# Attention's 32 steps written out, with another order of query chunks for each group of heads

## The edit

The loop is gone: the 32 steps are written out, and with them all counts that semaphores are compared with are constants. The first group keeps the order of chunks 0 to 7; each of the other three has its own, in which small chunks stand between large ones, and the last step of all is chunk 3. No maxima are made beyond the last step (`ahead`, `upto`). The keys and values of the next group are loaded in steps 1 to 4 of each group. The weights of the first expert, loaded twice before (in step 4 of either turn), are loaded once, in step 20. The second count of the routing follows the maxima of step 5 instead of step 4. In chunk 0 of the first group two of the four rows of blocks are paired instead of one.

```diff
-COUNT_AT = (2, 4)
+COUNT_AT = (2, 5)
+ORDER = ((0, 1, 2, 3, 4, 5, 6, 7), (0, 7, 1, 6, 2, 5, 3, 4), (4, 3, 5, 2, 6, 1, 7, 0), (7, 0, 6, 1, 5, 2, 4, 3))
...
-    paired = 1 if (w, c) == (0, 0) else TPC // 2
+    paired = TPC // 2
...
-    end = lambda m: j_base[m] if m <= LS else j_base[LS] + j_base[m - LS]
+    end = lambda m: j_base[min(m, LS)]
...
-        last = (i, k) == order[-1]
-        due = end(LS + AHEAD) if last else end(i + 2) if k >= len(units[i]) - 3 else 0
+        due = end(i + 2) if k >= len(units[i]) - 3 else 0
...
-    steps = [(0, c) for c in range(NC)] + [(1, c) for c in reversed(range(NC))]
+    steps = [(group, c) for group in range(NG) for c in ORDER[group]]
...
-    ahead = [(m, n) for m in range(LS + AHEAD) for n in range(len(jobs[m % LS]))]
+    ahead = [(m, n) for m in range(LS) for n in range(len(jobs[m]))]
...
+                for i in range(LS):
+                    sp.wait_ge(scored, s_base[i])
+                    if i + 1 + AHEAD < LS:
+                        load_q(i + 1 + AHEAD)
+                    group, at = divmod(i, NC)
+                    if group + 1 < NG and 1 <= at <= NC // 2:
+                        if group > 0 and at == 1:
+                            sp.wait_ge(pv_done, RING + u_base[NC * group])
+                        for c in (2 * (at - 1), 2 * (at - 1) + 1):
+                            load_k(group + 1, c)
+                            load_v(group + 1, c)
...
+                    if i == NC * (NG // 2) + NC // 2:
+                        sp.dma_start(keep["W1"][:, :, :], io["w1"][0, :, :].rearrange("(k p) f -> p k f", p=P)).then_inc(early, 16)
+                        sp.dma_start(keep["W2"][:, :, :], io["w2"][0, :, :].rearrange("(f p) d -> p f d", p=P)).then_inc(early, 16)
...
-                with pe.Fori(0, NG // 2) as g:
-                    behind = None
-                    at = j_base[AHEAD]
-                    for i in range(LS):
+                behind = None
+                at = j_base[AHEAD]
...
+                for i in range(LS):
+                    for k in range(len(units[i])):
...
+                        if k == rows_at(i) and i + 1 < LS:
+                            max_rows(i + 1, s_rows(i), s_rows(i) - 1, i + 2)
```

More of the change, by code:

```diff
@@ L566, in choose @@
         link_up(v.tensor_scalar(KEPT[:, :], FB[:, :], -1.0, 1.0, ALU.mult, ALU.add))
[L568 removed]
+    return constants, send_rows, count, take_counts, choose, zero_row, ZR
 HG = 4
@@ L602 @@
 AHEAD = 2
-COUNT_AT = (2, 4)
+COUNT_AT = (2, 5)
+ORDER = ((0, 1, 2, 3, 4, 5, 6, 7), (0, 7, 1, 6, 2, 5, 3, 4), (4, 3, 5, 2, 6, 1, 7, 0), (7, 0, 6, 1, 5, 2, 4, 3))
 def max_pass_pace(steps, units, jobs, j_base):
     LS = len(steps)
-    cost = [1.0 if j is None else len(hs) * (TPC if kc < steps[m % LS][1] else j + 1) / TPC for m in range(LS + AHEAD) for j, hs, kc in jobs[m % LS]]
+    cost = [1.0 if j is None else len(hs) * (TPC if kc < steps[m][1] else j + 1) / TPC for m in range(LS) for j, hs, kc in jobs[m]]
     work = [0.0] + list(itertools.accumulate(cost))
-    end = lambda m: j_base[m] if m <= LS else j_base[LS] + j_base[m - LS]
+    end = lambda m: j_base[min(m, LS)]
     order = [(i, k) for i in range(LS) for k in range(len(units[i]))]
@@ L617, in max_pass_pace @@
     for i, k in order:
-        last = (i, k) == order[-1]
-        due = end(LS + AHEAD) if last else end(i + 2) if k >= len(units[i]) - 3 else 0
+        due = end(i + 2) if k >= len(units[i]) - 3 else 0
         least.append(max(least[-1], due))
-        most.append(end(min(i + 1 + AHEAD, LS + AHEAD)))
+        most.append(end(i + 1 + AHEAD))
     path, at = [work[end(AHEAD)]], 0
@@ L655, in attend @@
     den = scratch["den"].rearrange("(g h) n -> g h n", g=NG)
-    steps = [(0, c) for c in range(NC)] + [(1, c) for c in reversed(range(NC))]
+    steps = [(group, c) for group in range(NG) for c in ORDER[group]]
     LS = len(steps)
     units = [key_blocks(c) for _, c in steps]
-    jobs = [[(j, (h,), kc) for kc in range(c) for j in range(TPC) for h in range(HG)] + diagonal_jobs(w, c) for w, c in steps]
+    jobs = [[(j, (h,), kc) for kc in range(c) for j in range(TPC) for h in range(HG)] + diagonal_jobs(c) for _, c in steps]
     for i, m in enumerate(COUNT_AT):
         jobs[m].append((None, (), i))
-    S_PER = sum(2 * len(u) + 1 for u in units)
-    J_PER = sum(len(j) for j in jobs)
-    U_PER = sum(len(u) for u in units)
     s_base = [1 + sum(2 * len(u) + 1 for u in units[:i]) for i in range(LS + 1)]
@@ L671, in attend @@
     rows_at = lambda i: len(units[i]) - 2
-    s_of = lambda i, k, pair: s_base[i] + 2 * k + pair + (1 if k > rows_at(i) else 0)
+    s_of = lambda i, k, pair: s_base[i] + 2 * k + pair + (1 if rows_at(i) < k and i + 1 < LS else 0)
     s_rows = lambda i: s_base[i] + 2 * (rows_at(i) + 1)
@@ L705, in _, with load_q @@
             def _(sp):
-                def load_q(group, i):
-                    c = steps[i % LS][1]
+                def load_q(i):
+                    group, c = steps[i]
                     for t in range(2):
@@ L718, in load_k, with load_v, store_sums @@
                             sp.dma_start(KS[w][TILE * t + r:TILE * t + r + HD, :, c * CH:(c + 1) * CH].bitcast(F32),
[L719 to L721 removed]
+                                         qk[a, 1, group, t, :, :, c * CH:(c + 1) * CH]).then_inc(kv_in[w][c], 16)
+                def load_v(group, c):
+                    w = group % 2
                     sp.dma_start(V[w][:, TPC * c:TPC * (c + 1), :],
[L723 to L726 removed]
+                                 vv[group, :, TPC * c:TPC * (c + 1), :]).then_inc(kv_in[w][c], 16)
+                def store_sums(i):
+                    group, c = steps[i]
                     for h in range(HG):
[L728 removed]
+                        sp.dma_start(ao[group, h, :, c * CH:(c + 1) * CH],
                                      OU[32 * h:32 * h + HD, i % 2, :]).then_inc(ou_out[i % 2], 16)
[L730 removed]
+                        sp.dma_start(den[group, h:h + 1, c * CH:(c + 1) * CH],
                                      OU[32 * h + HD:32 * h + HD + 1, i % 2, :]).then_inc(ou_out[i % 2], 16)
@@ L739, in _ @@
                     if c <= AHEAD:
-                        load_q(0, c)
-                    load_k(0, 0, c)
+                        load_q(c)
+                    load_k(0, c)
                     if c == 0:
                         load_picks(0)
-                    load_v(0, 0, c)
+                    load_v(0, c)
                 load_picks(1)
-                with sp.Fori(0, NG // 2) as g:
-                    here = sp.snap(g * 2)
-                    after = sp.snap((g + 1) % (NG // 2) * 2)
-                    for i in range(LS):
[L751 to L777, removed]
@@ L779, in _ @@
+                sp.wait_ge(ou_ready, LS + 1)
+                store_sums(LS - 1)
+                sp.wait_ge(early, 32)
                 for half in range(2):
@@ L814, in _, with max_job @@
             def _(pe):
-                def max_job(reads, i, off, job, used, q_need):
+                def max_job(i, off, job):
                     j, hs, kc = job
                     if j is None:
-                        if used is not None:
-                            pe.wait_ge(reduced, used)
+                        pe.wait_ge(reduced, off - 2)
                         return count(pe, ps[:, MB + off % 3, :], kc)
-                    w, c = steps[i % LS]
+                    group, c = steps[i]
+                    w = group % 2
                     width = CH if kc < c else P * (j + 1)
                     if hs[0] == 0 and j == 0 and kc == 0:
-                        pe.wait_ge(q_in[i % 4], q_need)
+                        pe.wait_ge(q_in[i % 4], 128 * (i // 4 + 1))
                     if hs[0] == 0 and j == 0:
-                        pe.wait_ge(kv_in[w][kc], 112 * (reads + 1) + (32 if kc == 0 else 0))
-                    if used is not None:
-                        pe.wait_ge(reduced, used)
+                        pe.wait_ge(kv_in[w][kc], 112 * (group // 2 + 1) + (32 if kc == 0 else 0))
+                    if off > 2:
+                        pe.wait_ge(reduced, off - 2)
                     bank = MB + off % 3
@@ L844, in hide_later_keys, with max_jobs @@
                     return nc.tensor.matmul(out, later_qk[half][rows, :], hide[rows, 0:n, :], start=False, stop=(half == 1))
-                def max_jobs(reads, i, off, at, used, q_need):
-                    j, _, kc = jobs[i % LS][at]
-                    single = j is None or kc < steps[i % LS][1]
+                def max_jobs(i, at):
+                    off = j_base[i] + at
+                    j, _, kc = jobs[i][at]
+                    single = j is None or kc < steps[i][1]
                     if at % 2 == 1 and not single:
@@ L873, in max_rows, with scores @@
                     mm.then_inc(scored, 1)
-                def scores(g, i, k, pair):
-                    w, c = steps[i]
+                def scores(i, k, pair):
+                    group, c = steps[i]
```

(155 more changed lines are left out.)

48 lines of the change are left out of this document (24 added, 24 removed).

## What the kernel has to compute

```python
xn = layernorm(x)                         # x: 1 x 4096 x 256
# attention block on xn: 16 heads of 16, causal, with rotary positions
normed = layernorm(xn) * ln1_g + ln1_b
q, k, v = split(normed @ Wqkv + bqkv); q, k = rope(q), rope(k)
scores = where(later key, -inf, q @ k.T / 4)
attn_out = softmax(scores) @ v
y = xn + attn_out @ Wo + bo
s = y + gelu(layernorm(y) @ W1 + b1) @ W2 + b2
# mixture of 8 experts on xn, capacity 512, with a second choice and a shared network
h = moe(xn)
return x + s * silu(h)
```

## Where the time went without the edit

| | before |
|---|---|
| time, median of 3 runs | 2620.93 us (2598.04 to 2629.26) |
| time of the profiled execution | 2626.92 us |
| its span | 2625.2 us |
| PE busy | 2345.5 us (89%) |
| DVE busy | 2026.0 us (77%) |
| ACT busy | 1473.0 us (56%) |
| granted TensorE clock, mean | 0.91 |

### One profiled run, no edit

How to read it: one execution, slowest core, us unless ns; L and a number is a source line. 1 busy time by engine, 2 the same in 40 slices (tenths; PEclk the granted TensorE clock), 3 DMA queues, 4 the chain that set the end, 5 groups by cost and what they waited for, 6 DMA issues and landing times. The chain is left out here.

```text
span 2625.2 us, 55602 instructions
## 1 busy us (share of the span) xinstructions
PE 2345.5 (89%) x18092; PEld 1387.0 (53%) x18092; DVE 2026.0 (77%) x3724; ACT 1473.0 (56%) x1730; POOL 314.3 (12%) x355
## 2 busy tenths in 40 slices
PE   0999958995999999999899999999999968886998
PEld 0889854442444444443444444444433457775888
DVE  7877746683899988876567999998887647776776
ACT  2434412452567788888545667788888623332443
POOL 2111120115000000000000000000000023333344
PEclk9999985586799999999767999999999979998999
DMA  4233257112000001111121100001011144443232
GB/s 126 81 128 120 104 121 123 30 33 102 10 10 6 6 10 30 30 32 37 36 71 30 42 10 10 10 10 29 27 34 32 26 113 128 128 128 98 64 96 72
DMA packets 147635, 153.25 MB, mean 58 GB/s; under 512 B 37417, under 2 KB 108297, under 8 KB 147273
## 3 DMA queue, kind: packets, MB, share of 16 engines
q1 hardware_dynamic: 144344, 142.04, 19.3%
q0 software_dynamic: 3072, 8.39, 0.9%
HBM read 98.23 MB, written 50.99 MB: 57 GB/s over the span
## 5 line engine op out<-in xcount | busy, mean ns | idle before, releaser
L1007 DVE TENSOR_REDUCE attn_MX<-psB 128x1 f32<-128x512 f32 (+3 forms) x2222 | 1357.7, 667 | 359.3 <-PE psB L833 218.1
L988 ACT ACTIVATE attn_PB<-psB 128x1024 f32<-128x1024 f32 (+3 forms) x1152 | 1063.0, 952 | 490.5 <-PE psB L887 358.7
L833 PE MATMUL psB<-attn_KS,attn_QS 52*128 52x512 f32 (+3 forms) x2352 | 705.0, 451 | 95.6 <-DVE attn_MX L1007 33.1
L908 PE MATMUL psB<-attn_PB,attn_V 128*32 128x256 f32 (+3 forms) x6800 | 681.1, 471 | 2.6 <-ACT attn_OU L972 1.6
L887 PE MATMUL psB<-attn_QS,attn_KS 52*128 52x512 f32 (+3 forms) x2304 | 593.6, 478 | 22.9 <-ACT attn_QS L966 17.2
L833 PEld LDWEIGHTS psB<-attn_KS,attn_QS 52*128 52x128 f32 x2352 | 379.3, 203 | 282.7 <-DVE attn_MX L1007 198.0
L887 PEld LDWEIGHTS psB<-attn_QS,attn_KS 52*128 52x128 f32 x2304 | 249.6, 196 | 458.7 <-ACT attn_PB L988 246.8
L908 PEld LDWEIGHTS psB<-attn_PB,attn_V 128*32 128x32 f32 x6800 | 144.8, 111 | 208.3 <-issue 163.5
L1168 POOL TENSOR_TENSOR W1L<-W,W1H 128x512 fp32r<-128x512 f32 x36 | 53.8, 1525 | 1499.8 <-ACT W1H L1245 1499.8
L43 PE MATMUL ps_experts<-W2H,HH_experts 128*128 128x256 f32 x256 | 84.0, 328 | 35.0 <-DVE Y_experts L1358 20.2
L966 ACT ACTIVATE attn_QS<-psB 4x1024 fp32r<-4x1024 f32 x66 | 67.0, 1016 | 77.1 <-PE psB L871 75.9
(11 more groups left out here) (223 smaller groups left out, 3030.3 us busy)
## 6 DMA issues: line engine op xcount, KB each, us to landing
W<-in_w SPq DMA_DIRECT2D x20, 1024.0 KB, 5.5
qk_parts<-proj_PT SPq DMA_DIRECT2D x32, 512.0 KB, 2.8
attn_KS<-qk_parts SPq DMA_DIRECT2D x240, 64.0 KB, 2.7
attn_QS<-qk_parts SPq DMA_DIRECT2D x210, 64.0 KB
attn_V<-v_rows SPq DMA_DIRECT2D x40, 256.0 KB, 3.2
v_rows<-proj_VA SPq DMA_DIRECT2D x32, 256.0 KB, 2.0
XI_experts<-rows_by_place SPq DMA_DIRECT2D x9, 512.0 KB, 6.6
AO_experts<-attention_sums SPq DMA_DIRECT2D x9, 512.0 KB, 7.0
```

The lines of the kernel that those rows point to most:

```text
L833: mm = nc.tensor.matmul(ps[:, bank, at * width:(at + 1) * width], QS[rows, i % 4, b, j * P:(j + 1) * P], KS[w][rows, b, kc * CH:kc * CH + ...
L908: mm = nc.tensor.matmul(ps[32 * h:32 * (h + 1), PV, cols], V[w][:, kb, 32 * h:32 * (h + 1)], PB[:, u % RING, h, cols], start=(k == 0 and f ...
L988: nc.scalar.activation(PB[:, u % RING, 2 * pair:2 * pair + 2, r * P:CH], ps[:, 2 * (s % 2):2 * (s % 2) + 2, r * P:CH], ACT.Exp, scale=HD * ...
L1007: nc.vector.tensor_reduce(MX[:, m % 4, first:first + 2 * n - 1:2, kc], ps[:, MB + off % 3, 0:n * w].rearrange("p (h n) -> p h n", h=n), AX ...
```

## A guess before measuring

Attention was taken as bound by TensorE, with VectorE close behind and the clock varying. Terms 45 + 20 + 5 = 70 us off 2621 gave 2551 us, range 2510 to 2610 us.

## Measured

Run time went down by 2.3%.

| | before | changed |
|---|---|---|
| time, median, first series (10 runs each) | 2618.86 us | 2558.85 us (2535.71 to 2586.28) |
| time, median, second series (22 and 6 runs) | 2628.87 us | 2549.35 us (2534.85 to 2582.61) |
| span of the profiled execution | 2625.2 us | 2559.7 us |
| instructions in the profile | 55602 | 48315 |
| granted clock, mean | 0.91 | 0.92 |

The ratio is 0.9769, with a 95% interval of 0.9732 to 0.9806; in the second series it is 0.9674 (0.9637 to 0.9711). The gain is thus 60 us in one series and 80 us in the other. The first interval reaches past 0.98, so that series alone leaves open whether the kernel is faster by more than 2%; the second says that it is. Runs more than 1.5% above the fastest of their kernel stand in the medians, but not in the ratios or in the fit at the end of the experiments.

A forecast was written before the change was run, and what follows sets the result against it.

The forecast's parts named there:

- the dip of its clock at the turn: Where descending and ascending chunk runs meet, clock 0.69 for 190 us: the new order removes most, about 45 us.
- the case that the prediction had as the strongest against it: Small steps between large ones lower the clock anew; dip spread, not removed: about 2615 us; chance of within 2% 0.34.
- 20 us from the unused maxima and from chunk 3 instead of chunk 0 as the last: Attention's end: without maxima nobody uses and with chunk 3 last, attention ends about 20 us earlier.
- 5 us from the hand-over between the turns of the loop: Between the loop's two turns: the hand-over gives perhaps 5 us.
- The slow start and the stand-still of 27.3 us: First group's slow start stays; the 27.3 us stand-still of PE's weight loads during token-row sending only moves later.
- The weights' loads are on no path: Expert weights loaded later are not on the path; no gain or cost was counted.

The follow-up runs named there:

- the one before and the one behind it: Old order written out, later loads, unused maxima kept, against the kernel before: 2603.67 us; changed kernel with new order in the last group only: 2600.12 us.
- the one with 54: Kernel before with steps written out and the second group's loads one step later, old order and unused maxima kept: 2603.67 us, ratio 0.9867.

## Looking back

### Why the prediction was right, and where only its sum was

The kernel took 2558.85 us in the series that the prediction was for (2618.86 before, ratio 0.9769) and 2549.35 us in a second one (2628.87 before, ratio 0.9674). The prediction was 2551 us, a gain of 70 us, with a range of 2510 to 2610 us. Single runs of one kernel differ by 40 us and more with the clock that TensorE was granted. So the parts are also compared at equal clock below: over 101 runs of all kernels, a microsecond of lost clock (the time, times the share of the clock that was missing) goes with 0.67 us of time, and what is left is the kernel's time with the clock taken out.

**The main cause is the new order of chunks in the second and third group of heads.** With the old order in those two groups and everything else changed, the kernel took 2600.12 us; with the new order there (and the weights loaded twice) 2551.7 us on the same chip. In every profile the second and third group together are 60 to 73 us shorter with it, and the last group is longer by less (17 to 30 us). These 48 us have two parts. One is the clock. In the old order the small chunks 2, 1, 0, 0, 1, 2 meet in the middle, TensorE's granted clock averaged 0.69 there for 190 us, and the three later groups together lost about 69 us of clock; in the new order they lost about 33 (37 and 52 in two further profiles). Over the runs the lost clock fell by 34 us, worth 23 us at the slope of 0.67. The other part, 25 us, is there at equal clock. This split rests on the slope: no run shows what a microsecond lost in the removed dip cost, and if it cost a whole one, the clock's part would be 34 us and the other 14. The traces show VectorE's load made even: busy for 88% and 91% of the second and third group instead of 78% and 86%. TensorE's weight loads for the maxima wait for VectorE 157.9 us instead of 209.5 us in all. Beside an ascending run of chunks the maxima of larger steps are made, so that VectorE was nearly always busy there (181.46 of 190 us between 1450 and 1640 us, TensorE 182.91) and less in the descending run. That evening-out is the likeliest reason for this part, but it is argued and not shown: no run isolated it from the other effects of the order, and TensorE's time outside its matmuls in the three groups fell only from 50 to 44 us.

Point by point:

- *TensorE binds attention, and the dip of its clock at the turn is worth 45 us.* The size was right (48 us), the make-up was not. The dip went, but the clock now falls where chunk 0 stands between large chunks: to a mean of 0.56 over 27 us around the first of them, and 0.77 and 0.89 over 30 us around the two others, 22 us of lost clock together. In each of three profiles it fell at the first of them after a wait of TensorE of 1.18 us for a hand-over by ScalarE. In two of the three it also fell behind the second group's chunk 2 (to 0.80 over 42 us in one). This is the case that the prediction had as the strongest against it; it took back part of the gain. What it had not counted, the part at equal clock, made up for it, and that is luck.
- *20 us from the unused maxima and from chunk 3 instead of chunk 0 as the last.* This term was mis-sized: together the two gave 4 us (2603.67 to 2600.12), and 4 at equal clock. Leaving out the maxima of the two steps that never come gave 24 us by the medians, 11 us at equal clock, and 17 us in the last group of the traces (359 to 342 us). The new end took most of it back: with the new order in the last group alone the kernel was 20 us slower (2580.16 to 2600.12), 7 us at equal clock and 6 us in the trace. The other 13 us of each of the two steps go with the mean clock: it was 0.923 in the kernel without the unused maxima and with the old order, over five runs, and 0.917 in the one before and the one behind it. How much of that is chance is open. A large chunk at the end is scored when almost no maxima are left; in the last 41 us VectorE was busy for 2.07 us and TensorE went at ScalarE's pace (36.07 us busy). The prediction saw the end of the old kernel as waste and did not ask what a larger last chunk would lack. It also took TensorE to be held up there by VectorE's unused reductions. Between 2083 and 2110 us TensorE's matmuls waited 1.1 us for VectorE and VectorE 9.9 us for TensorE: what the unused maxima took was TensorE's own time, at a clock of 0.60.
- *5 us from the hand-over between the turns of the loop.* Too small: writing out the steps, with the second group's keys and values loaded one step later, gave 30 us (ratio 0.9867). Writing out alone (with it went the repeated counts of the routing and a reloading of the first group's keys that nobody used) took the kernel to 0.9932 of before. The later loads alone, in the loop, gave 0.995, or 8 us in the mean over all runs with a standard error of 5: not clear of the noise. At equal clock the writing-out is worth 8 us and the later loads nothing; the rest of both is a higher clock, 0.911 and 0.914 instead of 0.906 alone, and 0.917 together. Where the clock is won, and whether the loads had any part in it, is not settled. In the single profiles attention's first four steps lost 71 us of clock before ((1 - 0.64) x 198 us) and 54, 56 and 59 us in the kernels with both or one of these parts, but 69 us in the kernel with the new order in the last group alone, whose start is the same as that of the one with 54. The profile of the written-out kernel has 47457 instructions instead of 55602; all but 27 of the missing 8145 are register, branch, semaphore and DMA-issuing instructions. That these make the 8 us was not tested.
- *The slow start and the stand-still of 27.3 us of TensorE's weight loads while the token rows are sent stay.* Right: the start has the same order, and the stand-still is 32.0 us now, one step later. What stops all three engines there was not tried.
- *The weights' loads are on no path.* Right: loaded twice, 2551.7 us, and 2428.4 us with the clock taken out, against 2428.3 and 2427.4 for the change itself.

So the sum, 45 + 20 + 5 = 70, was near 48 + 4 + 30 = 82 because 16 us too many at the end stood against 25 too few for the writing-out. That the middle value came within 8 us of the first result is in this part luck. In the first series the gain of the whole was only 60 us; the parts were not run beside it, so which of them was smaller there is open.

The clock is behind about half of the whole gain: the mean lost clock fell from 247 to 181 us in the second series, which is 44 us at the fitted slope of 0.67, and the time with the clock taken out fell by 38. (At a slope of 1 the clock would have 66 us of it.) The Trainium skill (TensorE: Matmul & The Clock Gate, section "Terms") puts the penalty of a throttled stretch at its length times the missing share of the clock, a slope of 1. The runs of one kernel among themselves show 0.67: time at half clock cost less than it could, which fits stretches paced by another engine or a wait; the runs don't separate these.

### What to carry to other kernels

Where steps of very unequal size run through a pipeline that works ahead, their order is a resource: two runs of small steps that met cost a stretch at a lower clock here (0.69 over 190 us), and a monotonic order keeps one engine busy nearly without a gap on the way up and leaves it idle on the way down. Before a small last step is exchanged for a large one, ask which engine sets its pace when the work made ahead has run out. And compare kernels at equal clock as well: with each run's mean clock beside its time, differences of 8 us could be told here in times that scatter by 40 and more.

### What the runs showed of the hardware that I had not expected

- TensorE stayed at the lower of its two levels, 1.2 GHz, for 70 us without a break (430 to 500 us in the kernel before), while it was busy for 96% of the time:

```profile
430.00:500.00 70.00, 67.40 (x382) 30.33 (x382) 42.27 (x71) 29.22 (x36) 8.73 (x20) 0.50 0.31 70
```

- The Trainium skill (TensorE: Matmul & The Clock Gate, section "Part 1: The HAM clock gate") says that activity releases the throttle. The trace agrees only in part: with TensorE busy nearly all the time the clock came to stay near full only at about 560 us.
- When it rises is not fixed. In the eight other traces, with the same order in the first group, the mean clock was 0.91 or more from 520 to 540 us, and in one already from 500 us; in the kernel before it was 0.65 there. Over its runs on one chip the time of the kernel before went from 2611.52 us at a mean clock of 0.917 to 2648.73 us at 0.897, and the fit over all runs leaves only 2.3 us that the mean clock doesn't explain.
